# Mask addition of two graph-attention layers moved from VectorE to GpSimd

## Chip, cores and metric

The kernel runs on one core of one Trainium2 chip. Times are microseconds (us) of device time of one execution. Before the change three runs gave 2495.63, 2503.8 and 2506.32, a median of 2503.8. Engines are named PE (TensorE), DVE (VectorE), ACT (ScalarE), POOL (GpSimd) and SP (SyncE, which only issues DMAs here).

## What is computed

Four graph layers over 625 nodes with 768 features and 10000 edges, each layer `x = x + f(relu(layernorm(x)))`, all float32. Layer 0 is a relational graph convolution with 8 edge types, applied twice, layer 1 one with 34 edge types and a graph convolution behind it. Layers 2 and 3 are graph attention, and they alone are touched by the change. Cut to what matters:

```python
# layer 2, twice (heads=8, width 96; then heads=1, width 768); layer 3 once (heads=12, width 64)
e = leaky_relu(al_s[src] + al_d[dst], 0.2)     # one score for each edge and head
m = segment_max(e, dst)
w = exp(e - m[dst])
alpha = w / segment_sum(w, dst)
out = segment_sum(h[src] * alpha, dst)         # 0.2-slope scores, softmax over a node's incoming edges
```

There are thus three attention phases, numbered n = 0, 1 and 2 in the kernel, with 8, 1 and 12 heads.

## The kernel before

The 625 nodes are padded to 640, five groups of 128 (`NG = 5`). Attention is computed densely: for a head, `zt` holds a 640 by 640 matrix of scores as five tiles of 128 source nodes (partitions) by 640 target nodes (elements of a partition). `CT` holds for each pair of nodes the logarithm of the number of edges between them, and -1e30 where there is none. Adding `CT` to the scores before the exponential both masks absent edges and counts repeated ones. `zt`, `rowS` and `rowM` are views of the buffer `arena`, and `CT` and `C` are views of `counts`; the profile uses these two names.

One head's path, tile by tile:

- `maximum` (DVE, L1255) finds the largest score of each target, five passes over 128x640, then four very small steps (L1259 to L1267) make two rows of terms out of it. PE transposes them (L1714), ACT copies them, SP stores them to `terms_d` and loads them back spread over all partitions.
- `z` (ACT, L735) writes a tile of `zt`: row term plus the source's term.
- `leaky` (DVE, L1278) takes the maximum of that and the 0.2-slope branch, in place.
- `masked` (DVE, L1286) adds `CT`, in place.
- `e` (ACT, L743) takes the exponential into `pt` (phase 1: into `h`).
- `one` in `tiles_` (PE, L1731) multiplies the tile by the source rows and sums into PSUM. In phase 1 that is L1764.
- `head_out` (DVE, L1296 to L1300) takes the reciprocal of the sum, and `put` writes the result: L1351 in phase 0; L1397, L1399 and L1401 (`residual`) in phase 2.

Each engine runs its own list in order. In phases 0 and 2 `all_heads` writes DVE's list for two heads at a time: `leaky` of tile i, `masked` of tile i-1, one or two passes of `maximum` for the heads two ahead, and `head_out` of an earlier head at tiles 3 and 8. ACT's list has `z` of tile i+3 ahead of `e` of tile i. `zt` has five tiles, and `z` of a tile waits until `e` has read its buffer five tiles earlier. `pt` has two. `l_ok` counts finished `leaky`, `d_ok` finished `masked`, `p_ok` finished `e`.

POOL's list ends with `gathers(2)`, the indirect loads of layer 1 (L478). In the attention phases it has nothing.

Of the kernel before, what the change touches and what calls it, by code (L numbers as in the profile page):

```python
# [13 lines left out]
ALU = mybir.AluOpType  # L14
# [9 lines left out]
NG = -(-N // P)  # L24
# [22 lines left out]
def gnn_kernel(nc, a, out):  # L47
    ctx = ExitStack()
    with ctx:
# [3 lines left out]
        def sem(name):  # L53
            return ctx.enter_context(nc.semaphore(name))
# [15 lines left out]
        zt = arena[:, 2560:5760].rearrange("p (b n) -> p b n", b=NG)  # L70
# [9 lines left out]
        CT = counts[:, 1]  # L80
# [27 lines left out]
        def edge(shape, dt=F32):  # L108
# [7 lines left out]
            if len(shape) == 3:  # L116
# [80 lines left out]
        S = {n: sem(n) for n in (  # L197
            "x_in edges_in dve_nop w64_in consts vec_ok ln_var ln_std ln_h hT_tp hT_hi hT_lo "
            "w_hi w_lo steps evac pool_idx pool_nop msg_oh agg_pe acc_out "
            "srt_rs srt_ps srt_rhs srt_mm srt_tab cnt_oh cnt_pe k_inv kinv_st w_pr w_done "  # L200
            "key_ok key_tp ov_ok urow_st urow_ok u_zero l_oh l_pe l_ix h_st lix_ok hc_tp hc_hi hc_lo "
            "v_in v_hi v_lo v_mm v_ev "
            "c_oh c_pe ct_tp ct_cp deg_ok deg_sq gcn_y gcn_mm gcn_ev x_ok ln_c ln_cc ct_ln "
            "elu_v elu_m elu_e bd_z bd_tp bd_ok ft_mm ft_ev chain out_st").split()}
# [7 lines left out]
        g_in = [sem(f"g_in{b}") for b in range(GB)]  # L212


        A = [{m: sem(f"{m}_{n}") for m in ("al_ok row_tp row_cp row_st rs0 rd0 rm0 mx mx_ok z_ok l_ok d_ok p_ok o_mm o_ev"
                                           + (" rs1 rd1 rm1 o_r" if n != 1 else "")).split()} for n in range(3)]

        FT_BANK = (0, 4, 6)
        HEADS = ((H2, C2), (1, D), (H3, C3))

# [50 lines left out]
        def _(sp):  # L271
# [117 lines left out]
            def attention(n, v, bias):  # L389
                H, s = HEADS[n][0], A[n]  # L390
                sp.wait_ge(s["row_cp"], 1)
# [48 lines left out]
        def _(pool):  # L440
# [40 lines left out]
            def gathers(phase):  # L481
                with pool.Fori(0, NT // GU) as it:
                    for j in range(GU):
                        gather(it, j, phase)
# [71 lines left out]
                pool.sem_inc(S["pool_nop"], 1)  # L556
            gathers(2)


        @block.scalar  # L560
        def _(act):
# [148 lines left out]
            def rows(n):  # L710

                H, s = HEADS[n][0], A[n]
                act.wait_ge(s["row_tp"], 1)
                act.activation(alT[0:H, :], psf[0:H, 1024:1024 + NP], cp).then_inc(s["row_cp"], 1)

            def head_rows(n, it, j):

                s = A[n]
                hd = 2 * it + j
# [5 lines left out]
            def tiles_(n, out_tile):  # L725
                H, s = HEADS[n][0], A[n]
                act.sem_inc(s["z_ok"], 10)

                def z(it, i):

                    j, t = i // NG, i % NG
                    if t == 0:
                        act.wait_ge(s[f"rd{j % 2}"], 16 * (it + j // 2) + 16)
                    act.wait_ge(s["p_ok"], 10 * it + i + 6)
                    act.activation(zt[:, t, :], rowZ[:, j % 2, :], ACT.Identity,  # L735
                                   bias=al[:, 0, t, ds(2 * it + j, 1)]).then_inc(s["z_ok"], 1)

                def e(it, i):

                    act.wait_ge(s["d_ok"], 10 * it + i + 1)  # L740
                    if H > 1:
                        act.wait_ge(s["o_mm"], 10 * it + i + 1)
                    act.activation(out_tile(i % 2, i % NG), zt[:, i % NG, :], ACT.Exp).then_inc(s["p_ok"], 1)  # L743

                def heads(it, m, last):

                    for i in range(m):
                        if not (last and i + 3 >= m):
                            z(it, i + 3)
                        e(it, i)  # L750
                        if i % NG == 3 and not last:
                            head_rows(n, it + 1, i // NG)
                for i in range(3):
                    z(0, i)
                if H == 1:
                    heads(0, NG, True)
                else:
                    with act.Fori(0, H // 2 - 1) as it:
                        heads(it, 2 * NG, False)
                    heads(H // 2 - 1, 2 * NG, True)  # L760
# [18 lines left out]
            for i in range(2 * NG):  # L779
                g = i % NG  # L780
                act.wait_ge(S["ft_mm"], i + 1)
                src = psf[:, FT_BANK[i % 3] * 512:FT_BANK[i % 3] * 512 + D]
                if i < NG:
# [12 lines left out]
        def _(dve):  # L796
            n_chain = [0]

            def link(ins):

                n_chain[0] += 1
                ins.then_inc(S["chain"], 1)
                dve.wait_ge(S["chain"], n_chain[0])
# [394 lines left out]
            for i in range(2 * NG):  # L1198
                j, cols = i // 2, slice((i % 2) * HALF, (i % 2 + 1) * HALF)
# [21 lines left out]
            def scores(n, v, parts):  # L1221
# [4 lines left out]
                for g, h0, h1, done, value in parts:  # L1226
# [8 lines left out]
                    link(ins)  # L1235
                dve.sem_inc(A[n]["al_ok"], 1)
                dve.sem_inc(S["vec_ok"], 2)
                link(dve.tensor_scalar(al[:, 2, :, 0:H], al[:, 0, :, 0:H], 0.2, None, ALU.mult))

            def maximum(n, it, j, groups):  # L1240

                s = A[n]
                hd = 2 * it + j
# [25 lines left out]
            def leaky(n, it, i):  # L1269
# [4 lines left out]
                if t == 0:  # L1274
# [2 lines left out]
                dve.sem_inc(S["dve_nop"], 1)  # L1277
                dve.scalar_tensor_tensor(zt[:, t, :], rowM[:, j, :], al[:, 2, t, ds(2 * it + j, 1)], zt[:, t, :],  # L1278
                                         ALU.add, ALU.max).then_inc(s["l_ok"], 1)

            def masked(n, it, i):

                s = A[n]
                t = i % NG
                dve.wait_ge(s["l_ok"], 10 * it + i + 11)
                dve.tensor_tensor(zt[:, t, :], zt[:, t, :], CT[:, t, :], ALU.add).then_inc(s["d_ok"], 1)  # L1286

            def head_out(n, it, j, put, steps):

# [12 lines left out]
            def all_heads(n, put, steps, beside=None):  # L1302

                H = HEADS[n][0]

                def pair(it, first, last):
                    for i in range(2 * NG):
                        leaky(n, it, i)
                        if i:
                            masked(n, it, i - 1)  # L1310
                        if i % NG < 3 and not last:
                            maximum(n, it + 1, i // NG, ((0, 1), (2, 3), (4,))[i % NG])
                        if i == 3 and not first:
                            head_out(n, it - 1, 1, put, steps)
                        if i == NG + 3:
                            head_out(n, it, 0, put, steps)
                    masked(n, it, 2 * NG - 1)
                for j in range(2):
                    maximum(n, 0, j, range(NG))
                pair(0, True, False)  # L1320
                with dve.Fori(1, H // 2 - 1) as it:
                    pair(it, False, False)
                pair(H // 2 - 1, False, True)
                if beside:
                    beside()
                head_out(n, H // 2 - 1, 1, put, steps)
# [38 lines left out]
            maximum(1, 0, 0, range(NG))  # L1365
            for t in range(NG):
                leaky(1, 0, t)
                if t:
                    masked(1, 0, t - 1)
            masked(1, 0, NG - 1)  # L1370
            dve.wait_ge(v_in[1], 80)
            link(dve.tensor_tensor(x[:], x[:], vec[:, 1, :].unsqueeze(1).to_broadcast([P, NG, D]), ALU.add))
            dve.sem_inc(S["vec_ok"], 1)
# [34 lines left out]
        def _(pe):  # L1408
# [362 lines left out]
            for i in range(2 * NG):  # L1771
# [3 lines left out]
                for kt in range(KT):  # L1775
                    o = FT_BANK[i % 3] * 512 + P * kt
                    rows_ = slice(P * g, P * (g + 1))
# [29 lines left out]
```

## Time and profile before

| | |
|---|---|
| median of three runs | 2503.8 us |
| the profiled execution | 2495.63 us, span of the trace 2493.9 us |
| PE | 2077.0 us busy (83%) |
| PE weight loads | 1758.0 us (70%) |
| DVE | 1192.5 us (48%) |
| ACT | 695.6 us (28%) |
| POOL | 574.5 us (23%) |
| attention phase 0 | about 2000 to 2107 us of the span |
| attention phase 1 | about 2176 to 2237 us |
| attention phase 2 | about 2280 to 2484 us |

Time is told from the span's start. A busy time is the sum of the engine's instructions. A DVE instruction's record overlaps that of the next by some 0.08 us, so what one costs in a full row of them is read from start to start. In the rows, `x20` is a count of instructions and the brackets at the end of a timeline row hold how long the engine sat idle before it, and what released it. "PEclk" is the granted clock of TensorE as a share of full speed.

### The profile page before, as it was taken

How to read it: one execution, taken by the hardware profiler on the slowest of the kernel's cores; microseconds unless marked ns; L12 is line 12 of the kernel's file. 1: busy time of each engine (PE TensorE's matmuls, PEld its weight loads, DVE VectorE, ACT ScalarE, POOL GpSimd, SP SyncE). 2: the span in 40 equal slices, each digit the busy share in tenths (PEclk: the TensorE clock that was granted, in tenths of full speed). 3: DMA queues.
4: the chain of work that ended last, by engine and by line, in shares of the span. 5: the costliest groups of instructions: out<-in, count | busy, mean ns of one | idle time of the engine just before them, and what ended most of it. 6: DMA issues, size and time to landing. Idle time of an engine off the chain costs nothing.

```text
span 2493.9 us, 35129 instructions
## 1 busy us (share of the span) xinstructions
PE 2077.0 (83%) x10546; PEld 1758.0 (70%) x10547; DVE 1192.5 (48%) x2113; ACT 695.6 (28%) x899; POOL 574.5 (23%) x628
## 2 busy tenths in 40 slices
PE   3999879989998799869999999967989656667875
PEld 3999865458788584458989999964456656636775
DVE  5841222243342362245555555432233689546995
ACT  1222220012222020024444555531010255113553
POOL 0001765610006726602112222104620000000000
PEclk9999999999999799989999999988999866775555
DMA  3456547834455237736877787756740022001211
GB/s 107 153 180 179 166 101 236 263 104 143 142 152 169 65 121 238 253 118 203 256 241 260 259 272 261 255 198 226 256 147 7 11 87 83 17 23 43 64 63 52
DMA packets 206658, 384.94 MB, mean 154 GB/s; under 512 B 19347, under 2 KB 174373, under 8 KB 206590
## 3 DMA queue, kind: packets, MB, share of 16 engines
q1 hardware_dynamic: 173934, 253.16, 31.1%
q0 software_dynamic: 31216, 128.89, 16.9%
q10 hardware_dynamic: 1440, 1.97, 0.2%
q8 instruction: 44, 0.72, 0.1%
q14 instruction: 24, 0.20, 0.0%
HBM read 295.56 MB, written 88.39 MB: 154 GB/s over the span
## 4 chain that ended last, share of the span: by engine, by line
PE 59%; DVE 15%; issue 10%; DMA 8%; another core or an unknown queue 3%; ACT 3%; POOL 1%; DVEq 1%; SPq 0%; POOLq 0%; ACTq 0%
PE ps L1564 38%; PE ps L1472 9%; DMA arena<-U,ixb 3%; DMA arena<-in_L_gnn_W_rel 3%; DVE arena L1255 2%; DVE arena L1278 2%; DVE arena L1286 1%; PE ps L1577 1%; PE ps L1764 1%; PE ps L1690 1%; PE ps L1731 1%; PE ps L1458 1%; PE ps L1456 1%; PE ps L1779 1%
## 5 line engine op out<-in xcount | busy, mean ns | idle before, releaser
L1564 PE MATMUL ps<-w_hi,hT_hi 128*128 128x384 f32 x2172 | 768.9, 354 | 69.4 <-DVE hT_lo L1002 24.2
L1564 PE MATMUL ps<-w_lo,hT_hi 128*128 128x384 f32 x2172 | 740.9, 341 | 2.4 <-issue 2.4
L1564 PE MATMUL ps<-w_hi,hT_lo 128*128 128x384 f32 x2172 | 741.1, 341 | 2.1 <-issue 2.1
L1564 PEld LDWEIGHTS ps<-w_hi,hT_hi 128*128 128x128 f32 x2172 | 420.0, 193 | 85.4 <-issue 47.2
L1564 PEld LDWEIGHTS ps<-w_lo,hT_hi 128*128 128x128 f32 x2172 | 419.7, 193 | 4.7 <-issue 4.6
L1564 PEld LDWEIGHTS ps<-w_hi,hT_lo 128*128 128x128 f32 x2172 | 418.3, 193 | 4.3 <-issue 4.3
L1472 PE MATMUL ps<-arena,onehot 128*128 128x512 f32 x1008 | 352.2, 499 | 40.7 <-issue 18.3
L1472 PEld LDWEIGHTS ps<-arena,onehot 128*128 128x128 f32 x1008 | 183.5, 191 | 210.1 <-issue 200.6
L478 POOL DMA_INDIRECT arena<-U,ixb x252 | 244.1, 969 | 136.1 <-issue 69.1
L1731 PE MATMUL ps<-R,arena 128*128 (+2 forms) x1000 | 211.4, 394 | 62.5 <-ACT arena L743 62.3
L1731 PEld LDWEIGHTS ps<-R,arena 128*128 128x128 f32 x1000 | 201.8, 305 | 78.8 <-issue 76.0
L1030 DVE TENSOR_TENSOR w_lo<-arena,w_hi 128x2304 fp32r<-128x2304 f32 x67 | 171.4, 2558 | 146.0 <-ACT w_hi L626 140.2
L575 ACT ACTIVATE arena<-ps 128x384 f32<-128x384 f32 x160 | 78.0, 491 | 528.4 <-PE ps L1564 395.4
L955 DVE TENSOR_SCALAR onehot<-iota,tab,wgt 128x128 f32<-128x128 f32 x252 | 88.7, 362 | 284.8 <-PE ps L1472 211.1
L838 DVE TENSOR_TENSOR w_lo<-arena,w_hi 128x2304 fp32r<-128x2304 f32 x45 | 114.8, 2556 | 126.7 <-ACT w_hi L568 112.7
L626 ACT ACTIVATE w_hi<-arena 128x2304 fp32r<-128x2304 f32 x67 | 142.6, 2129 | 63.9 <-DMA arena<-in_L_gnn_W_rel 63.9
L464 POOL COPY ixb<-ix 128x6 int32 (+1 forms) x70 | 22.2, 317 | 555.9 <-DMA urow_d<-counts 238.2
L537 POOL COPY lixb<-lidx 128x2 int32 x34 | 35.0, 1029 | 383.4 <-PE ps L1577 352.0
L631 ACT ACTIVATE arena<-ps 128x384 f32<-128x384 f32 x136 | 66.4, 488 | 195.0 <-PE ps L1564 176.3
L1002 DVE SCALAR_TENSOR_TENSOR hT_lo<-ps,hT_hi 128x512 fp32r<-128x512 f32 x102 | 70.1, 687 | 96.3 <-ACT hT_hi L608 96.3
L1417 PE MATMUL ps<-ident,h 128*128 128x128 f32 x210 | 41.7, 363 | 86.9 <-DVE h L822 60.3
L743 ACT ACTIVATE arena<-arena 128x640 f32<-128x640 f32 x100 | 73.4, 734 | 108.0 <-DVE arena L1286 93.2
(226 smaller groups left out, 2117.6 us busy)
## 6 DMA issues: line engine op xcount, KB each, us to landing
arena<-in_L_gnn_W_rel SPq DMA_DIRECT2D x74, 1152.0 KB, 5.9
U<-arena SPq DMA_DIRECT2D x292, 192.0 KB
arena<-in_L_gnn_W SPq DMA_DIRECT2D x36, 1152.0 KB
U<-z SPq DMA_DIRECT2D x28, 864.0 KB
arena<-terms_d SPq DMA_DIRECT2D x42, 320.0 KB, 3.8
arena<-rows_d SPq DMA_DIRECT2D x21, 320.0 KB, 3.6
arena<-in_L_gnn_root SPq DMA_DIRECT2D x4, 1152.0 KB
arena<-U,ixb POOLq DMA_INDIRECT x252
```

The costliest lines, as they stand in the source:

```text
L478: pool.indirect_dma_start(out=gat[:, b, :], out_offset=None, in_=U[0:NP * (R0, R0, R1)[phase], :], in_offset=bass.IndirectOffsetOnAxis(ap= ...
L575: act.activation(dst, ps[:, (o + g) % 2, 0:HALF] if len(dst.shape) == 2 else ps[:, (o + g) % 2, 0:HALF].rearrange("p (h c) -> p h c", h=ds ...
L626: act.activation(w_hi[:, 1 - j], raw[:, 1 - j], cp).then_inc(S["w_hi"], 1)
L631: act.activation(ust[:, TC * j + g, :], ps[:, g, 0:HALF], cp).then_inc(S["evac"], 1)
L743: act.activation(out_tile(i % 2, i % NG), zt[:, i % NG, :], ACT.Exp).then_inc(s["p_ok"], 1)
L838: dve.tensor_tensor(w_lo[:, o % 2], raw[:, o % 2], w_hi[:, o % 2].bitcast(F32), ALU.subtract).then_inc(S["w_lo"], 1)
L955: dve.tensor_scalar(onehot[:, b, :], iota[:, 1:P + 1], tab[:, 1, ds(t, 1)], wgt[:, ph // 2, ds(t, 1)], ALU.is_equal, ALU.mult).then_inc(S[ ...
L1002: dve.scalar_tensor_tensor(hc[j][1][:, 2 * i:2 * i + 2, :], ps[:, 7, :].rearrange("p (k n) -> p k n", k=2), 0.0, hc[j][0][:, 2 * i:2 * i + ...
L1030: dve.tensor_tensor(w_lo[:, 1 - j], raw[:, 1 - j], w_hi[:, 1 - j].bitcast(F32), ALU.subtract).then_inc(S["w_lo"], 1)
L1472: ins = pe.matmul(sums(c0, g), onehot[:, b, :], gat[:, o % GB, c0:c1], start=False, stop=True, skip_group_check=True)
L1564: ins = pe.matmul(acc, l, r[:, j, kt, :], start=(n == 0), stop=(n == 3 * KT - 1))
L1731: ins = pe.matmul(ps[:, 6 + j, (c + 1) * g:(c + 1) * (g + 1)], pt[:, b, P * g:P * (g + 1)], R[:, t, ds((2 * it + j) * (c + 1), c + 1)], st ...
```

## The change

A table `ADD_DVE` says which of the five tiles keep their addition of `CT` on DVE: none in phases 0 and 2, tiles 1 and 3 in phase 1. All others are done by POOL, in a new loop behind its last gather, which waits for `leaky` of the tile (`l_ok`) and counts a new semaphore `q_ok`. ACT's exponential waits for `q_ok` or `d_ok`, by tile. DVE's list loses `masked`; what it keeps in phase 1 stands inside `leaky`. The arithmetic is the same, and so are the buffers.

```diff
+        ADD_DVE = ((), (1, 3), ())
@@ POOL, behind gathers(2)
+            def q_tiles(n):
+                H, s = HEADS[n][0], A[n]
+                def one(it, j, t):
+                    if t in ADD_DVE[n]:
+                        return
+                    pool.wait_ge(s["l_ok"], 5 * (2 * it + j) + t + 11)
+                    pool.tensor_tensor(zt[:, t, :], zt[:, t, :], CT[:, t, :], ALU.add).then_inc(s["q_ok"], 1)
+                if H == 1:
+                    for t in range(NG):
+                        one(0, 0, t)
+                else:
+                    with pool.Fori(0, H // 2) as it:
+                        for j in range(2):
+                            for t in range(NG):
+                                one(it, j, t)
+            pool.wait_ge(S["ct_ln"], 1)
+            for n in range(3):
+                q_tiles(n)
@@ ACT, ahead of the exponential
-                    act.wait_ge(s["d_ok"], 10 * it + i + 1)
+                    j, t = i // NG, i % NG
+                    by_dve = [u for u in range(NG) if u in ADD_DVE[n]]
+                    by_pool = [u for u in range(NG) if u not in ADD_DVE[n]]
+                    if t in ADD_DVE[n]:
+                        act.wait_ge(s["d_ok"], len(by_dve) * (2 * it + j) + by_dve.index(t) + 1)
+                    else:
+                        act.wait_ge(s["q_ok"], len(by_pool) * (2 * it + j) + by_pool.index(t) + 1)
@@ DVE, leaky
                                          ALU.add, ALU.max).then_inc(s["l_ok"], 1)
-
-            def masked(n, it, i):
-
-                s = A[n]
-                t = i % NG
-                dve.wait_ge(s["l_ok"], 10 * it + i + 11)
-                dve.tensor_tensor(zt[:, t, :], zt[:, t, :], CT[:, t, :], ALU.add).then_inc(s["d_ok"], 1)
+                if t - 1 in ADD_DVE[n]:
+                    dve.wait_ge(s["l_ok"], k + 10)
+                    u = zt[:, t - 1, :]
+                    dve.tensor_tensor(u, u, CT[:, t - 1, :], ALU.add).then_inc(s["d_ok"], 1)
@@ DVE, all_heads (and the same in phase 1)
                         leaky(n, it, i)
-                        if i:
-                            masked(n, it, i - 1)
...
-                    masked(n, it, 2 * NG - 1)
```

On DVE, in phase 2, from the last pass of `maximum` to `head_out`, before the change (`ISA` is that pass and the read of its result, L1278 is `leaky`, L1286 is `masked`):

```order
L1278 SCALAR_TENSOR_TENSOR arena<-arena,al 128x640
L1286 TENSOR_TENSOR arena<-arena,counts 128x640
L1255 ISA arena,mxt<-arena,counts 128x640
L1255 ISA mxt 128x1
L1259 TENSOR_TENSOR mz<-mxt,al 128x5
L1261 SCALAR_TENSOR_TENSOR mz<-mz 128x5
L1266 SCALAR_TENSOR_TENSOR mcol<-al,mz 128x5
L1267 TENSOR_TENSOR mcol<-al,mz 128x5
L1278 SCALAR_TENSOR_TENSOR arena<-arena,al 128x640
L1286 TENSOR_TENSOR arena<-arena,counts 128x640
L1296 TENSOR_SCALAR rz<-ps 128x5
```

The same place after it (L1283 is the pass of `maximum`, L1306 is `leaky`):

```order
L1306 SCALAR_TENSOR_TENSOR arena<-arena,al 128x640
L1283 ISA arena,mxt<-arena,counts 128x640
L1283 ISA mxt 128x1
L1287 TENSOR_TENSOR mz<-mxt,al 128x5
L1289 SCALAR_TENSOR_TENSOR mz<-mz 128x5
L1294 SCALAR_TENSOR_TENSOR mcol<-al,mz 128x5
L1295 TENSOR_TENSOR mcol<-al,mz 128x5
L1306 SCALAR_TENSOR_TENSOR arena<-arena,al 128x640
L1321 TENSOR_SCALAR rz<-ps 128x5
```

The two additions between are gone, and nothing else moved. On POOL, the list before ended with its last gathers and a branch to the end:

```order
L478 DMA arena<-U,ixb 128x768
L473 REGISTER_ALU
L478 DMA arena<-U,ixb 128x768
L482 REGISTER_ALU
L482 COMPARE_AND_BRANCH
L49 UNCONDITIONAL_BRANCH
```

After it the loops of the three phases stand there; this is where phase 2's begins (its body has ten additions, five for each head of a pair):

```order
L573 UNCONDITIONAL_BRANCH
L573 ISA
L568 TENSOR_TENSOR arena<-arena,counts 128x640
L567 REGISTER_ALU
L568 TENSOR_TENSOR arena<-arena,counts 128x640
L567 REGISTER_ALU
L568 TENSOR_TENSOR arena<-arena,counts 128x640
L567 REGISTER_ALU
```

The 105 additions are split into 103 on POOL (40, 3 and 60) and 2 on DVE.

## Rows read from the trace of the kernel before

**Rows 1.** The page, chain of work that ended last, by engine.
```profile
PE 59%; DVE 15%; issue 10%; DMA 8%; another core or an unknown queue 3%; ACT 3%; POOL 1%; DVEq 1%; SPq 0%; POOLq 0%; ACTq 0%
```

**Rows 2.** Busy time by stretch: attention phase 0, phase 2.
```profile
core 0: us, PE busy (x) PEld busy (x) DVE busy (x) ACT busy (x) POOL busy (x), PEclk, DMA share, GB/s
2009.00:2107.00 98.00, 74.59 (x395) 68.02 (x395) 94.31 (x186) 62.12 (x89) 0.00 (x0) 0.66 0.20 63
...
2299.00:2484.00 185.00, 141.18 (x621) 132.23 (x621) 156.62 (x319) 92.75 (x132) 0.00 (x0) 0.50 0.20 63
```

**Rows 3.** Who waited for whom, 2299 to 2484 us.
```profile
ACT arena L743 <- DVE arena L1286: 66.0, 40, 2.6
...
PE ps L1731 <- ACT arena L743: 35.8, 29, 8.3
```

**Rows 4.** The same view, 2009 to 2107 us.
```profile
ACT arena L743 <- DVE arena L1286: 27.3, 20, 1.9
```

**Rows 5.** Timeline of DVE, phase 2, one head: start, duration, line, operation.
```profile
2352.13 0.89 DVE L1278 SCALAR_TENSOR_TENSOR arena<-arena,al 128x640 f32<-128x640 f32 x1 [0.34 <-DVE x L1401]
...
2361.99 0.08 DVE L1255 DVE_READ_ACCUMULATOR2_ANT mxt<- 128x1 f32 x1
2362.22 0.17 DVE L1259 TENSOR_TENSOR mz<-mxt,al 128x5 f32<-128x5 f32 x1 [0.15 <-DVE mxt L1255]
...
2363.11 0.88 DVE L1278 SCALAR_TENSOR_TENSOR arena<-arena,al 128x640 f32<-128x640 f32 x1
2363.91 0.82 DVE L1286 TENSOR_TENSOR arena<-arena,counts 128x640 f32<-128x640 f32 x1
2364.65 0.16 DVE L1296 TENSOR_SCALAR rz<-ps 128x5 f32<-128x5 f32 x1
...
2366.32 0.49 DVE L1401 SCALAR_TENSOR_TENSOR x<-kinv,x 128x320 f32 x1
2367.14 0.89 DVE L1278 SCALAR_TENSOR_TENSOR arena<-arena,al 128x640 f32<-128x640 f32 x1 [0.34 <-DVE x L1401]
```

**Rows 6.** Timeline of DVE, phase 0, from one head to the next.
```profile
2046.26 0.88 DVE L1278 SCALAR_TENSOR_TENSOR arena<-arena,al 128x640 f32<-128x640 f32 x1
...
2058.77 0.16 DVE L1296 TENSOR_SCALAR rz<-ps 128x5 f32<-128x5 f32 x1
...
2059.88 0.88 DVE L1278 SCALAR_TENSOR_TENSOR arena<-arena,al 128x640 f32<-128x640 f32 x1
```

**Rows 7.** Timeline of PE, phase 0, ten records to a tile.
```profile
2048.78 4.58 PE L1731 MATMUL ps<-R,arena 128*128 x20
...
2056.36 1.35 PE L1731 MATMUL ps<-R,arena 128*128 x10 [0.91 <-ACT arena L743]
```

**Rows 8.** Timelines of POOL, a small copy alone and beside DVE.
```profile
1089.54 0.19 POOL L537 COPY lixb<-lidx 128x2 int32 x1 [31.44 <-DMA h_d<-h]
...
1172.94 1.43 POOL L537 COPY lixb<-lidx 128x2 int32 x1 [11.19 <-PE ps L1577]
...
921.09 4.21 POOL L464 COPY ixb<-ix 128x6 int32 x1 [38.74 <-DVE ov L990]
```

**Rows 9.** Timelines of DVE at those moments.
```profile
1171.77 2.56 DVE L1030 TENSOR_TENSOR w_lo<-arena,w_hi 128x2304 fp32r<-128x2304 f32 x1 [0.95 <-ACT w_hi L626]
...
920.64 2.54 DVE L838 TENSOR_TENSOR w_lo<-arena,w_hi 128x2304 fp32r<-128x2304 f32 x1
923.11 2.14 DVE L1011 TENSOR_TENSOR R<-R,vec 128x1920 f32<-128x1920 f32 x1
```

**Rows 10.** Two lines of DVE: duration ns min/median/max, first and last start.
```profile
L955 DVE TENSOR_SCALAR onehot<-iota,tab,wgt x252: 338/347/582, 392.8 to 1834.8; 128x128 f32<-128x128 f32 x126
...
L931 DVE TENSOR_TENSOR counts<-counts,arena x14: 414/422/486, 252.2 to 368.8; 128x252 f32<-128x252 f32 x14
```

**Rows 11.** Timelines of POOL and DVE around 1005 us.
```profile
1005.46 0.95 POOL L478 DMA_INDIRECT arena<-U,ixb  x1 [0.31 <-issue]
...
1005.88 0.57 DVE L955 TENSOR_SCALAR onehot<-iota,tab,wgt 128x128 f32<-128x128 f32 x1 [0.96 <-PE ps L1472]
```

**Rows 12.** Timeline of POOL at the start, two fills of memory.
```profile
0.79 0.74 POOL L441 MEMSET x<- 128x768 f32 x1 [0.29 <-POOLq L1797]
1.47 0.20 POOL L442 MEMSET ident<- 128x128 f32 x1
```

More of the change, by code:

```diff
@@ L212, in gnn_kernel @@
         g_in = [sem(f"g_in{b}") for b in range(GB)]
-        A = [{m: sem(f"{m}_{n}") for m in ("al_ok row_tp row_cp row_st rs0 rd0 rm0 mx mx_ok z_ok l_ok d_ok p_ok o_mm o_ev"
+        A = [{m: sem(f"{m}_{n}") for m in ("al_ok row_tp row_cp row_st rs0 rd0 rm0 mx mx_ok q_ok z_ok l_ok d_ok p_ok o_mm o_ev"
                                            + (" rs1 rd1 rm1 o_r" if n != 1 else "")).split()} for n in range(3)]
+        ADD_DVE = ((), (1, 3), ())
         FT_BANK = (0, 4, 6)
@@ L1367, in _ @@
                 leaky(1, 0, t)
-                if t:
-                    masked(1, 0, t - 1)
-            masked(1, 0, NG - 1)
             dve.wait_ge(v_in[1], 80)
```

## The prediction, made before the changed kernel ran

> **What bounds the kernel now.** I read the chain of waits first, then the busy times by stretch, then the waits and the timelines of the two long attention phases. Over the whole span the chain is 59% PE and 15% DVE [rows 1], which says little about this change: most of it is in the layers ahead of attention, and nothing there moves. In the two stretches the change touches the picture turns. DVE is busy 94.31 of 98 us in phase 0 and 156.62 of 185 us in phase 2, POOL not at all, PE 74.59 and 141.18, ACT 62.12 and 92.75 [rows 2]. The waits agree: the exponential on ACT waited 66.0 us for L1286 in phase 2, 27.3 us in phase 0, and PE in turn 35.8 us for the exponential [rows 3, 4]. So DVE sets the pace of a head, and L1286 is the last thing ahead of ACT.
>
> A head takes 2367.14 - 2352.13 = 15.01 us in phase 2 and 2059.88 - 2046.26 = 13.62 us in phase 0 [rows 5, 6]. DVE's share in it, from start to start: leaky 2363.91 - 2363.11 = 0.80, masked 2364.65 - 2363.91 = 0.74, the small steps behind the maximum 2363.11 - 2361.99 = 1.12, the head's output 2367.14 - 2364.65 = 2.49 in phase 2 and 2059.88 - 2058.77 = 1.11 in phase 0. Five leaky and five masked are 7.70, which leaves 15.01 - 7.70 - 1.12 - 2.49 = 3.70 for five passes of the maximum, 0.74 each. It is a full row: nothing in a head is idle on DVE but some tenths inside the small steps.
>
> **What the change removes.** Five times 0.74 = 3.70 us of DVE in each of 20 heads, plus three additions in phase 1. If POOL did them unseen, a head would fall to 11.31 us of DVE work in phase 2 and 9.92 in phase 0.
>
> **What it adds.** 103 additions of 128x640 on POOL, and for each a step from DVE to POOL and on to ACT. The trace has no such operation, so I bound it by POOL's fills [rows 12]. The fill of 768 elements took 0.74 us and that of 128 took 0.20, so 0.84 ns an element and 0.09 us fixed: one stream of 640 elements would be 0.63 us, the low end, since an addition can't do less than write its result. It also reads two operands. If reads and the write ran one after another it would be 0.09 + 3 x 0.54 = 1.71 us, the high end. I take two streams at a time of the three, that is 0.09 + 2 x 0.54 = 1.17, and add 0.13 for the wait and the start that a fill doesn't have, 1.30 us. Both ends stay in the range.
>
> The Trainium skill has a measured price, in GPSIMD Engine Reference, section 3.1: a float32 addition of 2048 elements takes GpSimd 4.497 us. Scaled to 640 that is an estimate of 1.41 us, which would put 103 x 0.11 = 11 us on the sum below; no run here shows it yet.
>
> By itself 5 x 1.30 = 6.5 us of POOL in a head of 11 is no bound. What decides is whether POOL can work while DVE does, and here the trace speaks against the change. POOL's copy of two elements takes 0.19 us when DVE is quiet. Started at 1172.94 it took 1.43, ending at 1174.37, and DVE's subtraction of two SBUF operands ran from 1171.77 to 1174.33 [rows 8, 9]. A copy at 921.09 lasted 4.21 us, to 925.30, across two such operations of DVE in a row, ending at 923.18 and 925.25. POOL waits until the two-operand operation is over. The other way round is there too: L955 takes 0.347 us as a rule and up to 0.582, L931 (two SBUF operands) 0.422 and up to 0.486 [rows 10]. The L955 at 1005.88 with 0.57 us started 0.42 us into a POOL instruction [rows 11]. So the two engines hold something that only one can have.
>
> The Trainium skill, SBUF — State Buffer, section "SBUF: two separate sides", names it: VectorE and GpSimd share a pair of SBUF ports under an exclusive lock, kept for a whole instruction, by VectorE when it has two SBUF inputs, and "the other fully blocks". By that rule, the trace agrees for POOL behind DVE with its 1.43 us; for DVE behind a POOL addition no run here shows it yet.
>
> Leaky, the passes of the maximum, two of the output's three steps in phase 2 (L1399, L1401) and the small steps all read two SBUF operands. So I count a head as those plus POOL's five. In phase 2 DVE has 11.31 us left. Free of the conflict are the output's 2.49 less the two 0.49 us steps, 1.51, and the gaps in the small steps, 1.12 - 4 x 0.17 = 0.44. Contested: 11.31 - 1.95 = 9.36. POOL adds 5 x (1.30 + 0.10) = 7.00, where 0.10 is for handing over, from the 0.04 by which the copies end after DVE, and up to 0.06 by which L931 was lengthened (0.486 - 0.422). Together 16.36, which is 1.35 more than 15.01, times 12 heads = 16 us. In phase 0 the output (PSUM and one small SBUF operand) is all free: 9.92 - 1.11 - 0.44 = 8.37, plus 7.00 = 15.37, which is 1.75 more than 13.62, times 8 = 14 us. In phase 1 three additions of 1.40 take the place of 0.74 in a chain that PE waits for: 2 us. Sum +32 us.
>
> Beside it: ACT has 92.75 us for 12 heads, 7.7 a head, and PE 11.8 a head, both under 16.36, so neither is a bound. The row terms of a head are stored and fetched two heads ahead, with more time than before. No DMA moves, since POOL's loop stands behind its last gather, and nothing is queued behind it on POOL.
>
> Against the profiled execution, 2495.63 + 32 = 2528. That execution was the fastest of three, 8 us under the median of 2503.8; from the median it is 2536, which I forecast.
>
> **The rivals.**
>
> 1. *No conflict that matters; POOL works beside DVE* (faster). For it: five additions need 6.5 us of POOL in a head, and the long blocked copies stand behind an operation of 2.56 us, not behind ones of 0.8. Against it: rows 8 to 11. PE becomes the bound in phase 2 at 141.18 / 12 = 11.8 us a head, so 15.01 - 11.8 = 3.2 x 12 = 38 us go. In phase 0 a tile costs PE 2.29 us at the lower clock and 1.35 at the higher [rows 7], a head 11.5 or 6.8, against DVE's 9.92: 2.1 to 3.7 x 8 = 17 to 30 us go. Together 55 to 68 us, less the time that the last tiles take to drain through one more engine: 2443 to 2455, I say 2450.
> 2. *POOL's hold is short, and the two effects cancel* (no change). A head breaks even where five holds equal what is left: 15.01 - 9.36 = 5.65, or 1.13 each with the hand-over, 1.03 without; in phase 0, 5.25, or 0.95 without. If POOL needs the ports for its reads alone, which may be 1.0 us or less of its 1.3, the time stays at 2504, give or take 12.
> 3. *Nothing overlaps* (slower still). At 921 us POOL lost the race twice in a row. If POOL gets in only when DVE's row of ready work has run dry, the free steps of DVE hide nothing: a head is 11.31 + 7.00 = 18.31 in phase 2, +3.3 x 12 = 40, and 9.92 + 7.00 = 16.92 in phase 0, +3.3 x 8 = 26, with phase 1 +68: 2572. A POOL addition of 1.7 us instead of 1.3 gives about the same, 103 x 0.4 = 41 on top of 32: 2577.
>
> **How the numbers follow.** Forecast 52%, rival 1 22%, rival 2 10%, rival 3 16%. The forecast's own range is 2512 to 2562, a POOL addition of 1.1 to 1.55 us at 10 us a tenth. The sum moves with the unknown price: at 0.63 us it would be 103 x 0.67 = 69 less, on the side of rival 1; there DVE and PE would be the bound before that. Cases of both signs hold most of the chance, so the range that should hold the time 8 times in 10 is wide, 2450 to 2574. A change under 0.5%, 12 us, is about what a measurement of this kernel can't tell from none. Faster by over that: rival 1 and a little of rival 2, 0.24. Within: 0.10. Slower: 0.66.
>
> **What would show it.** The price: POOL's additions in the trace, from start to start, 1.3 to 1.5 us where DVE is idle, and longer in the loop. The conflict: leaky and the passes of the maximum, now 0.88 and 0.82 us in duration, grow by up to one POOL addition, or POOL's records begin with a wait and end 0.04 us behind DVE's. The pace: from leaky to leaky one head on, 16.4 us in phase 2 and 15.4 in phase 0. PE waits for the exponential more than 35.8 us, and the exponential for POOL. The prediction is wrong if DVE's durations stay at 0.88 and 0.82 while POOL's additions run beside them, and a head takes 12 us; its mechanism would be right and its size wrong if a head takes 15 or 18.

## The result, and the profile after

The changed kernel takes 2541.8 us in the median of four runs (2537.2 to 2549.8), the kernel before, on the same chip, 2501.7. The ratio is 1.0165 [1.0135, 1.0196]: slower by 40.1 us, where 32 us, and a time of 2536 us, were forecast. The profiled execution took 2542.5 us, its span is 2540.7 us, and the mean granted clock was 0.871, against 0.885 before.

From the page of the kernel after, the chain by engine and the groups of costs (busy us, mean ns | idle time ahead, and what ended it):

```profile
PE 52%; issue 18%; DVE 9%; POOL 9%; DMA 7%; another core or an unknown queue 2%; ACT 2%; POOLq 0%; SPq 0%; DVEq 0%; ACTq 0%
...
L568 POOL TENSOR_TENSOR arena<-arena,counts 128x640 f32<-128x640 f32 x103 | 206.4, 2016 | 471.4 <-DVE arena L1306 471.4
...
L1283 DVE CUSTOM_DVE_ANT_0 arena<-arena,counts 128x640 f32<-128x640 f32 x105 | 143.5, 1401 | 23.3 <-DMA arena<-rows_d 23.3
...
L1306 DVE SCALAR_TENSOR_TENSOR arena<-arena,al 128x640 f32<-128x640 f32 x105 | 114.1, 1112 | 21.6 <-ACT arena L757 10.3
```

L568 is POOL's new addition, 2.0 us long in the mean. L1283 is the pass of the maximum (L1255 before) and L1306 is leaky (L1278 before). A pass of the maximum takes 1.40 us in the mean, where 0.82 was the duration of each before. Against [rows 1] the chain has gained 8 points of POOL and lost 6 of DVE.

Busy time of the two long phases, one stretch of phase 0 and one of phase 2:

```profile
core 0: us, PE busy (x) PEld busy (x) DVE busy (x) ACT busy (x) POOL busy (x), PEclk, DMA share, GB/s
2016.00:2126.00 110.00, 82.39 (x383) 73.80 (x383) 106.47 (x145) 60.28 (x86) 76.16 (x39) 0.59 0.18 55
2324.00:2513.00 189.00, 140.46 (x599) 128.31 (x599) 178.46 (x255) 93.78 (x133) 117.00 (x59) 0.50 0.17 53
```

Beside [rows 2]: DVE has 64 instructions fewer in a stretch of phase 2 that is 4 us longer (and holds 11.1 heads instead of 12.3), and yet is busy 178.46 us instead of 156.62. The time is not in what it does but in how long its records last, since a record counts the wait for something shared as busy.

Who waited for whom, 2325 to 2513 us (total us, times, longest):

```profile
POOL arena L568 <- DVE arena L1306: 170.8, 41, 101.0
ACT arena L771 <- POOL arena L568: 94.7, 54, 2.8
...
PE ps L1750 <- ACT arena L771: 52.0, 41, 7.7
```

[Rows 3] had 66.0 us of ACT behind DVE's addition and 35.8 us of PE behind ACT. Both have grown, and the engine that ACT waits for is POOL.

One head of phase 2 on DVE, from one leaky of a tile 0 to the next (start, duration, line):

```profile
2387.39 1.71 DVE L1306 SCALAR_TENSOR_TENSOR arena<-arena,al 128x640 f32<-128x640 f32 x2 [0.34 <-DVE x L1420]
2389.01 2.15 DVE L1283 CUSTOM_DVE_ANT_0 arena<-arena,counts 128x640 f32<-128x640 f32 x1
...
2391.10 2.15 DVE L1283 CUSTOM_DVE_ANT_0 arena<-arena,counts 128x640 f32<-128x640 f32 x1
...
2393.18 0.88 DVE L1306 SCALAR_TENSOR_TENSOR arena<-arena,al 128x640 f32<-128x640 f32 x1
2393.98 0.81 DVE L1283 CUSTOM_DVE_ANT_0 arena<-arena,counts 128x640 f32<-128x640 f32 x1
...
2394.72 2.15 DVE L1283 CUSTOM_DVE_ANT_0 arena<-arena,counts 128x640 f32<-128x640 f32 x1
...
2398.58 1.26 DVE L1287 TENSOR_TENSOR mz<-mxt,al 128x5 f32<-128x5 f32 x1 [0.15 <-DVE mxt L1283]
2399.88 0.17 DVE L1289 SCALAR_TENSOR_TENSOR mz<-mz 128x5 f32<-128x5 f32 x1
...
2401.36 0.16 DVE L1321 TENSOR_SCALAR rz<-ps 128x5 f32<-128x5 f32 x1
...
2402.41 1.00 DVE L1418 TENSOR_TENSOR kinv<-kinv,h 128x320 f32<-128x320 f32 x1
...
2404.36 0.89 DVE L1306 SCALAR_TENSOR_TENSOR arena<-arena,al 128x640 f32<-128x640 f32 x1 [0.34 <-DVE x L1420]
```

and POOL in the same head:

```profile
2388.35 4.21 POOL L568 TENSOR_TENSOR arena<-arena,counts 128x640 f32<-128x640 f32 x2 [2.27 <-DVE arena L1306]
2394.13 2.06 POOL L568 TENSOR_TENSOR arena<-arena,counts 128x640 f32<-128x640 f32 x1 [1.57 <-DVE arena L1306]
2397.76 2.05 POOL L568 TENSOR_TENSOR arena<-arena,counts 128x640 f32<-128x640 f32 x1 [1.57 <-DVE arena L1306]
2401.52 1.54 POOL L568 TENSOR_TENSOR arena<-arena,counts 128x640 f32<-128x640 f32 x1 [1.71 <-DVE arena L1306]
```

A head is 2404.36 - 2387.39 = 16.97 us, where it was 15.01 [rows 5]. Five additions left DVE (5 x 0.74 = 3.70). Five DVE instructions grew: three passes of the maximum take 2.09 from start to start instead of 0.74 (+1.35 each), the first small step, of five elements, 2399.88 - 2398.58 = 1.30 instead of 0.21 (+1.09), and the output's second step 1.00 instead of 0.49 (+0.51). The sum closes: 15.01 - 3.70 + 4.05 + 1.09 + 0.51 = 16.96.

The two timelines together show how. POOL's third addition starts at 2394.13 while the pass of 2393.98 runs, and can't go on until that ends at about 2394.72. The next pass, issued at 2394.72, lasts 2.15 - 0.81 = 1.34 us longer: it waits for POOL. POOL's addition ends at 2396.19. Where it doesn't have to wait for DVE, at 2401.52, it takes 1.54. So POOL holds what both need for 1.34 us of its 1.54. These 1.34 us, by which the neighbour on DVE is delayed, are called the hold from here on.

By stage, from a phase's first pass of the maximum to the next phase's (for phase 2 to the end), phase 0 takes 201.5 us instead of 184.5, phase 1 106.4 instead of 103.7, phase 2 230.9 instead of 210.3: together 40.3 us, close to the 40.1 between the medians. The profiled execution has 6.6 us more, ahead of attention, where the program is the same.

The list of phase 0 ends with steps over half of `h` between the last two heads' outputs. DVE before:

```profile
2106.62 2.15 DVE L1342 TENSOR_TENSOR h<-h,vec 128x1920 f32<-128x1920 f32 x1
2108.80 1.36 DVE L1343 TENSOR_SCALAR R<-h 128x1920 f32<-128x1920 f32 x1
```

and after:

```profile
2126.62 3.49 DVE L1364 TENSOR_TENSOR h<-h,vec 128x1920 f32<-128x1920 f32 x1
2130.15 2.57 DVE L1365 TENSOR_SCALAR R<-h 128x1920 f32<-128x1920 f32 x1
```

The addition L1364 has two SBUF operands and grew by 3.49 - 2.15 = 1.34. L1365 takes the minimum of one SBUF operand and a constant, and it grew too, by 2.57 - 1.36 = 1.21, beside the last of POOL's additions of this phase, which ended at 2131.50. So two SBUF operands are not the only way to meet POOL's hold.

### The profile page after: what moved, and what is told of

Its sections match the earlier page's. It is cut to its first block, busy times and chain, and to the rows that moved or that the text cites. A ratio compares the mean times of both kernels' runs of the same rounds, so it can differ in the third digit from the quotient of the medians.

```text
span 2540.7 us, 35267 instructions
## 1 busy us (share of the span) xinstructions
PE 2106.4 (83%) x10546; PEld 1781.6 (70%) x10547; DVE 1231.7 (48%) x2010; ACT 695.8 (27%) x899; POOL 774.1 (30%) x731
## 4 chain that ended last, share of the span: by engine, by line
PE 52%; issue 18%; DVE 9%; POOL 9%; DMA 7%; another core or an unknown queue 2%; ACT 2%; POOLq 0%; SPq 0%; DVEq 0%; ACTq 0%
PE ps L1583 32%; PE ps L1491 12%; POOL arena L568 6%; POOL counts L495 3%; DMA arena<-in_L_gnn_W_rel 2%; DMA arena<-U,ixb 2%; PE ps L1596 1%; PE ps L1709 1%; PE ps L1477 1%; PE ps L1475 1%; PE ps L1436 1%; DVE w_lo L866 1%; DVE counts L917 1%; DMA x<-in_x 1%
## 5 line engine op out<-in xcount | busy, mean ns | idle before, releaser
L568 POOL TENSOR_TENSOR arena<-arena,counts 128x640 f32<-128x640 f32 x103 | 206.4, 2016 | 471.4 <-DVE arena L1306 471.4
L1750 PE MATMUL ps<-R,arena 128*128 (+2 forms) x1000 | 223.9, 406 | 86.8 <-ACT arena L771 86.8
L1750 PEld LDWEIGHTS ps<-R,arena 128*128 128x128 f32 x1000 | 210.1, 314 | 109.0 <-issue 100.2
L1283 DVE CUSTOM_DVE_ANT_0 arena<-arena,counts 128x640 f32<-128x640 f32 x105 | 143.5, 1401 | 23.3 <-DMA arena<-rows_d 23.3
L538 POOL COPY lixb<-lidx 128x2 int32 x34 | 25.7, 756 | 394.9 <-PE ps L1596 362.4
L1306 DVE SCALAR_TENSOR_TENSOR arena<-arena,al 128x640 f32<-128x640 f32 x105 | 114.1, 1112 | 21.6 <-ACT arena L757 10.3
L653 ACT ACTIVATE arena<-ps 128x384 f32<-128x384 f32 x136 | 66.3, 487 | 202.3 <-PE ps L1583 178.2
```

The costliest lines, as they stand in the source:

```text
L568: pool.tensor_tensor(zt[:, t, :], zt[:, t, :], CT[:, t, :], ALU.add).then_inc(s["q_ok"], 1)
L1283: dve.tensor_tensor_reduce(mx_scr[g % 3], rowS[:, j, :], C[:, g, :], 1.0, -3.0e38, ALU.add, ALU.max, mxt[:, j, g:g + 1]).then_inc(s["mx"], 1)
L1750: ins = pe.matmul(ps[:, 6 + j, (c + 1) * g:(c + 1) * (g + 1)], pt[:, b, P * g:P * (g + 1)], R[:, t, ds((2 * it + j) * (c + 1), c + 1)], st ...
```

## The experiments

Three kernels put one extra operation of POOL into the kernel *before*, a hundred times, released by leaky as the change's additions are, and with nobody waiting for it. What they cost is then the conflict alone. Two more take away one of leaky's SBUF operands, two change the order on DVE, one moves only one tile's addition, and the last puts together what was learned.

**A write that reads nothing.**

```diff
+ in phases 0 and 2, on POOL, for each tile:
+     pool.wait_ge(s["l_ok"], 5 * (2 * it + j) + t + 11)
+     pool.memset(oh_w, 0.0).then_inc(s["w_ok"], 1)     # 128x1280 f16, unused memory
```

> The kernel before, with its mask additions on DVE, and 100 extra fills on POOL beside them in phases 0 and 2 (each writes 128x1280 float16 of unused memory, about 1.2 us, and reads nothing from SBUF), started by leaky like the moved additions. No engine waits for them. Theory A (exclusion: a DVE instruction with two SBUF operands and a POOL instruction that reads SBUF can't run together, and each waits for the whole of the other): no change, within 6 us of 2502, and leaky and the passes of the maximum keep 0.88 and 0.82 us, if it is the read side alone that is shared. Theory A2 (any POOL instruction on SBUF excludes DVE): each fill stretches a DVE instruction by about 1 us, 100 x 1.1 less what hides, +60 to +100 us. Theory B (no exclusion; the addition is merely slower on POOL and its result comes later): no change.

Measured: 1.000 [0.9971, 1.0028]. POOL's fill and DVE's pass of the maximum (ns min/median/max):

```profile
L572 POOL MEMSET oh_s<- x100: 1164/1164/1165, 2030.2 to 2484.2; 128x1280 f16 x100
...
L1274 DVE CUSTOM_DVE_ANT_0 arena<-arena,counts x105: 812/818/826, 2014.6 to 2456.8; 128x640 f32<-128x640 f32 x105
```

A hundred instructions of 1.164 us beside two-operand instructions of DVE, and neither ever grew by more than 0.01 us. POOL being busy, its semaphores and its writes cost DVE nothing. The Trainium skill (SBUF — State Buffer, section "SBUF: two separate sides") has it that a VectorE operation with two SBUF inputs contends only with a GpSimd operation that reads SBUF. The trace agrees, with 1.164 us of fill and 0.82 us of maximum side by side. The same section has the lock kept for the whole instruction, as the prediction cites it, and there the traces differ and decide: POOL's hold is 1.34 us of a record of 1.54 above, and 0.51 us of one of 0.92 in the next run.

**One operand read.** The same kernel with

```diff
-     pool.memset(oh_w, 0.0)
+     pool.tensor_copy(oh_w.bitcast(F32), C[:, t, :])   # 128x640 f32
```

> The kernel before with 100 extra copies on POOL of 128x640 float32 (one operand read from SBUF, into unused memory), as in the run with extra additions, where the time rose by 103 us and each blocked DVE instruction grew by 1.33 us. Theory A with the read port as what is shared: one operand instead of two is read in about half the time, so a hold of 0.6 to 0.75 us, and the rise is a good half of that of the additions less the same hidden part: about +40 us (30 to 60). Theory A3 (a POOL instruction that reads holds on for its whole run, whatever it reads): the hold is as long as the copy's record, 0.7 to 1.2 us, +50 to +90 us. Theory B: no change.

(The run with extra additions that it speaks of is the next one below, which was made first.)

Measured: 1.0166 [1.0131, 1.0201], +37.7 us. The same view:

```profile
L1274 DVE CUSTOM_DVE_ANT_0 arena<-arena,counts x105: 810/821/1333, 1998.4 to 2475.8; 128x640 f32<-128x640 f32 x105
...
L572 POOL COPY oh_s<-counts x100: 923/992/1396, 2014.1 to 2506.8; 128x640 f32<-128x640 f32 x100
```

A copy holds DVE up by 1.333 - 0.821 = 0.51 us, less than the 0.6 to 0.75 expected, and its own record lasts at least 0.92. The fill, with the same bytes written, cost nothing.

**Two operands read.** The same with `pool.tensor_tensor(oh_w.bitcast(F32), C[:, t, :], CT[:, t, :], ALU.add)`.

> The kernel before, with 100 extra additions of 128x640 float32 on POOL in phases 0 and 2 (C plus CT into unused memory), started by leaky. Their result is used by nobody, and nothing waits for them. Theory A: DVE's head of 15.01 us has 13.06 us of two-operand work and POOL's five holds of 1.34 + 0.1 = 7.2 us, so a head takes about 20.3 us in phase 2 (+5.3 x 12 = 63 us) and 19.3 in phase 0 (+5.7 x 8 = 45 us): +108 us, near 2610; leaky, masked and the maximum show durations up to 0.82 + 1.34 = 2.15 us. Theory B: nothing waits for the additions, so the time stays at 2502 within 6 us.

Measured: 1.0421 [1.0381, 1.0460], +102.6 us, 1.03 us for each addition. The same view:

```profile
L1274 DVE CUSTOM_DVE_ANT_0 arena<-arena,counts x105: 808/822/2162, 2009.8 to 2549.8; 128x640 f32<-128x640 f32 x105
...
L572 POOL TENSOR_TENSOR oh_s<-counts x100: 1727/1797/2204, 2025.4 to 2589.4; 128x640 f32<-128x640 f32 x100
```

The hold is 2.162 - 0.822 = 1.34 us. It is the hold of the change, though the record here is 1.727 us at the least, longer than the 1.54 there: DVE pays the hold and not the record. Nothing, 0.51, 1.34 for no, one, two operands read: the price is in POOL's reads. This is what the change pays, in a kernel from which nothing was taken.

**Leaky with one SBUF operand, in the changed kernel.** ACT copies the row that leaky reads into a part of PSUM that attention leaves unused, once per head.

```diff
+ act.activation(psM(j), rowM[:, j, :], cp).then_inc(s["m_ps"], 1)     # once per head
- dve.scalar_tensor_tensor(zt[:, t, :], rowM[:, j, :], al..., zt[:, t, :], ...)
+ dve.scalar_tensor_tensor(zt[:, t, :], psM(j), al..., zt[:, t, :], ...)
```

> The changed kernel (additions on POOL), with the row operand of leaky copied once a head into PSUM by ACT, so that leaky reads one SBUF operand instead of two. ACT's extra 0.7 us a head is in its idle time. Theory A: leaky (5 x 0.80 = 4.0 us a head) no longer conflicts and keeps 0.82 to 0.88 us, while the maximum and the small steps still stretch. Contested in phase 2: 9.36 - 4.0 + 7.2 = 12.6 us, with PE at 11.8 a head: about 13 us a head against 16.96 now, -48 us; in phase 0 8.37 - 4.0 + 7.2 = 11.6 against 15.44, -31 us at most, PE at 9.3 to 11.5. Together 60 to 80 us under the changed kernel's 2542: 2460 to 2480, so faster than the kernel before by 20 to 40 us. Theory B: the route of a tile through DVE, POOL and ACT is as long as it was, so it stays at 2542 within 10 us, or a little longer for the copy.

Measured: 1.0117 [1.0070, 1.0164], a miss (0.98 to 0.99 was expected). First the durations of leaky (L1313) and the maximum (L1290), ns min/median/max; then DVE and POOL in one stretch of phase 2:

```profile
L1313 DVE SCALAR_TENSOR_TENSOR arena<-ps,al,arena x105: 872/876/886, 2033.4 to 2506.1; 128x640 f32<-128x640 f32 x105
...
L1290 DVE CUSTOM_DVE_ANT_0 arena<-arena,counts x105: 806/822/2158, 2017.7 to 2480.4; 128x640 f32<-128x640 f32 x105
```

```profile
2394.19 0.87 DVE L1313 SCALAR_TENSOR_TENSOR arena<-ps,al,arena 128x640 f32<-128x640 f32 x1
2394.99 0.81 DVE L1290 CUSTOM_DVE_ANT_0 arena<-arena,counts 128x640 f32<-128x640 f32 x1
...
2395.73 2.15 DVE L1290 CUSTOM_DVE_ANT_0 arena<-arena,counts 128x640 f32<-128x640 f32 x1
```

```profile
2395.14 2.04 POOL L571 TENSOR_TENSOR arena<-arena,counts 128x640 f32<-128x640 f32 x1 [1.57 <-DVE arena L1313]
```

The mechanism held: no leaky of 105 grew. The gain did not come, since I had not followed the order. POOL's addition is released by the end of a leaky, and what stands behind a leaky is the maximum, whose operands are both in SBUF: the addition of 2395.14 falls on the passes of 2394.99 and 2395.73. A leaky that contends with nothing is no cover if it never runs while POOL adds. Heads went from 16.96 to 16.35 us in phase 2, and from 15.44 to 14.45 in phase 0.

**The same copy in the kernel before**, without POOL's additions.

> The kernel before (additions on DVE) with the same copy of leaky's row operand into PSUM: the control for the copy itself. POOL is idle here, so both theories say no change, within 6 us of 2502, if a PSUM operand costs DVE as much as an SBUF one (0.82 against 0.88 us in duration; if start to start falls from 0.80 to 0.75, 100 x 0.05 = 5 us faster).

Measured: 1.0032 [1.0009, 1.0054], slightly slower. Heads stayed as they were (15.0 us from output to output in phase 2); the two phases start 1.5 to 2 us later, because the copy stands ahead of the first z and waits for its row. So the copy costs some 0.3% by itself, and what it gains beside POOL is the conflict's.

**The order, on top of the copy.** One pass of the maximum behind each leaky, where two, two and one stood behind the first three.

```diff
-   if i % NG < 3 and not last:
-       maximum(n, it + 1, i // NG, ((0, 1), (2, 3), (4,))[i % NG])
+   if not last:
+       maximum(n, it + 1, i // NG, (i % NG,))
```

> The additions on POOL, leaky's row operand in PSUM, and in addition one pass of the maximum behind each of the five leaky instead of two, two and one behind the first three. With the operand in PSUM alone leaky kept 0.88 us, but a POOL addition starts when leaky ends, so it fell on the maximum: a head went only from 16.96 to 16.35 us. In the new order each POOL addition waits for one pass of the maximum and then runs beside the next leaky (0.80 of its hold of 1.34). Theory A: a tile costs 0.74 + 1.39 = 2.13 us, five 10.7, the small steps 1.1 with one hold in them, the output 2.5 with one addition under it: 13.3 to 13.9 us a head in phase 2, 12.2 to 12.8 in phase 0, so 20 to 35 us under the kernel before of the same chip. Theory C (the POOL route's own delay bounds the head, not the exclusion): 16 us or more a head, as without the new order.

Measured: 0.9981 [0.9960, 1.0002], where the changed kernel has 1.0165: the loss is gone, the gain of 20 to 35 us isn't there. DVE in phase 2:

```profile
2374.82 0.87 DVE L1313 SCALAR_TENSOR_TENSOR arena<-ps,al,arena 128x640 f32<-128x640 f32 x1
2375.62 1.36 DVE L1290 CUSTOM_DVE_ANT_0 arena<-arena,counts 128x640 f32<-128x640 f32 x1
...
2376.91 0.87 DVE L1313 SCALAR_TENSOR_TENSOR arena<-ps,al,arena 128x640 f32<-128x640 f32 x1
2377.71 1.36 DVE L1290 CUSTOM_DVE_ANT_0 arena<-arena,counts 128x640 f32<-128x640 f32 x1
```

POOL at the same time:

```profile
2374.17 6.31 POOL L571 TENSOR_TENSOR arena<-arena,counts 128x640 f32<-128x640 f32 x3
```

Its additions stand one behind the other, each waiting for a pass to end. Now POOL's hold lies beside the leaky of the next tile, and only what is left of it, 1.34 - 0.80 = 0.54, shows in the pass behind: 0.82 + 0.54 = 1.36. The heads of phase 0, 12.7 us, came as expected. Those of phase 2, 14.4 to 14.8, did not reach 13.3 to 13.9: with the last pass of the maximum later in the head, PE's transposition of its result waits, and ACT in its fixed order behind it. From the waits between 2301 and 2462 us:

```profile
ACT arena L748 <- PE ps L1740: 40.4, 10, 4.6
PEld ps L1740 <- DVE mcol L1302: 27.2, 10, 3.4
```

That is ten times 4.0 us of ACT in phase 2.

**The order alone**, in the changed kernel, with leaky's two SBUF operands.

> The changed kernel with the new order of the maximum alone, leaky's row operand in SBUF as before: the control for the order. Theory A: leaky, the maximum and POOL's addition all exclude each other, so the sum of a head is the same in any order: 16.5 to 17.2 us a head in phase 2, no more than 5 us from the changed kernel (about 1.6% over the kernel before). Theory C: if the order helped by itself, the head falls to 14 us here too.

Measured: 1.0119 [1.0098, 1.0140], where some 1.6% was expected. Heads 16.8 and 15.2 us, against 16.96 and 15.44; the growth moved from the maximum to leaky:

```profile
2406.60 0.82 DVE L1283 CUSTOM_DVE_ANT_0 arena<-arena,counts 128x640 f32<-128x640 f32 x1
...
2407.35 2.16 DVE L1306 SCALAR_TENSOR_TENSOR arena<-arena,al 128x640 f32<-128x640 f32 x1
```

The intervals of 1.0117 and 1.0119 both overlap that of 1.0165, so these ratios don't say how much each edit brings. The traces say more, one profiled execution each. From the first pass of the maximum to the end, attention takes 498.6 us in the kernel before, 538.8 in the changed one, 519.9 with the copy (18.9 less), 534.4 with the order (4.4 less, about what its heads give) and 494.3 with both. Each alone leaves a loss; together they take off 44.5, nearly twice the sum of the two.

**Only tile 3 to POOL**, in the kernel before.

```diff
+        ADD_POOL = ((3,), (), (3,))
```

> The kernel before, with one addition of five on POOL, that of tile 3 in phases 0 and 2, whose place on DVE is followed by the head's output: in phase 2 1.06 us of instructions that read PSUM and not two SBUF operands, in phase 0 1.1 us. Theory A: the hold of 1.34 + 0.05 us blocks DVE for 0.3 us in both, against 0.74 us of DVE that go: 0.4 us a head less, 20 heads, 8 us faster (0.3%), a head at 14.6 in phase 2. A head's latency has POOL's 1.5 us in it once. Theory D (any POOL addition costs the same wherever it stands, a fifth of the changed kernel's 40 us): 8 us slower.

Measured: 0.9982 [0.9965, 0.9999], about 4 us where I had expected 8. Beside the head's output this addition is mostly hidden, here POOL and then DVE:

```profile
2405.98 2.05 POOL L567 TENSOR_TENSOR arena<-arena,counts 128x640 f32<-128x640 f32 x1 [12.83 <-DVE arena L1296]
```

```profile
2406.97 0.49 DVE L1417 TENSOR_TENSOR kinv<-ps,rz 128x320 f32<-128x320 f32 x1
2407.61 0.78 DVE L1419 TENSOR_TENSOR kinv<-kinv,h 128x320 f32<-128x320 f32 x1
```

It starts behind an instruction of DVE, holds until about 2407.9, and costs the output's second step 0.78 - 0.49 = 0.29, against the 0.74 that left. Heads of phase 2 average 14.72 instead of 15.01, not the 0.45 less that these two figures give; what takes the rest isn't known. That the addition costs the same wherever it stands, and the kernel 8 us more, is refuted.

**All that helps, together.** From the changed kernel: the copy to PSUM in phases 0 and 2, now made at tile 3 of the head before, one pass behind each leaky, tile 4's addition and all of phase 1's back on DVE, and the row transposition one tile later on PE and ACT.

```diff
-        ADD_DVE = ((), (1, 3), ())
+        ADD_DVE = ((4,), tuple(range(NG)), (4,))
@@ PE
-                            if t == 2:
+                            if t == 3:
                                 head_rows(n, it + 1, j)
```

> The changed kernel with four edits: leaky takes the row operand from PSUM (ScalarE copies it there) in phases 0 and 2, one pass of the maximum stands behind each leaky, GpSimd adds the mask for tiles 0 to 3 only while VectorE keeps tile 4's and all of phase 1's, and the head's row transposition stands one tile later in both in-order lists, PE's and ScalarE's. Theory (GpSimd's addition holds the shared ports for 1.34 us; a one-SBUF-operand leaky of 0.80 lies beside it, what is left, 0.54, delays the next pass): a head of phase 2 is 4 x (0.80 + 1.36) + 0.80 + 0.74 + 0.74 + 1.12 + 1.7 = about 13.7 us against 15.0 before, and one of phase 0 about 12.3 against 13.6, so some 1.3 x 20 = 26 us under the kernel before, less a few for the copies ahead of each phase: 22 us faster, ratio 0.991. The rival, that these gains are eaten by latency between four engines as in x6_psum_order, says no difference from that run: ratio 0.998, heads of 14.5 and 12.7 us.

Measured: 2485.1 us against 2498.3, 0.9951 [0.9928, 0.9973]. Heads take 13.76 us in phase 2 and 12.08 in phase 0, where I had 13.7 and 12.3. In phase 2 that is partly luck. The head from 2362.37 to 2376.13 has three stretched passes and two plain ones, 5.35 us from start to start, where I had four and one, 6.18; its small steps take 0.91 instead of 1.12; and its output, which I put at 1.7, takes 2.78, with its second step stretched from 0.49 to 0.77:

```profile
2370.16 0.15 DVE L1341 TENSOR_SCALAR rz<-ps 128x5 f32<-128x5 f32 x1
...
2371.22 0.77 DVE L1443 TENSOR_TENSOR kinv<-kinv,h 128x320 f32<-128x320 f32 x1
...
2372.94 0.88 DVE L1323 SCALAR_TENSOR_TENSOR arena<-ps,al,arena 128x640 f32<-128x640 f32 x1 [0.33 <-DVE x L1445]
```

ACT's wait for the transposition is gone from the head of the waits (2296 to 2449 us), where its largest are now:

```profile
ACT arena L774 <- DVE arena L1331: 20.2, 9, 2.5
ACT arena L774 <- POOL arena L571: 18.0, 27, 1.3
```

Phase 0 is 6.3 us shorter than before (178.2), phase 2 11.8 us (198.5). Of this 18, some 4 us came back ahead of attention in the profiled execution. I had expected 22 us and a ratio of 0.991, which lies outside the interval; the medians differ by 13.3. The heads came out and their number was wrong: 20 heads times 1.3 counts the first and last of each phase, which have another make-up. The whole interval lies below 1; the gain itself is about the 0.5% that a measurement of this kernel can tell from none. No run has this order with all additions on DVE, so what part of the 0.5% is owed to POOL's help isn't shown.

## Why the prediction was right, and where its sizes were off

**What bounds the kernel: right.** DVE's list sets a head and everything around it follows; the sum of its records closes the head of 16.97 us to 0.01.

**The price of one addition.** I put 1.30 us for POOL's addition and 0.10 for handing over, 1.40 together. Alone it is 1.54 (the shortest of 103 records has 1.532), above the 1.3 to 1.5 that I named for the trace; the hold that DVE sees is 1.34. I made the record 0.24 too short and let DVE pay all of it and more, where it pays the hold. The two errors nearly cancel, which is luck: 5 x (1.40 - 1.34) = 0.30 us too much a head. The estimate of 1.41 us, scaled from the figure in the Trainium skill (GPSIMD Engine Reference, section 3.1), is nearer to the 1.54 than mine, and would have given 43 us against 40 measured; that it lands nearer is partly luck, as the record isn't what is paid.

**What the free steps of DVE hide: the step that failed in phase 2.** I let all of the 1.95 us that need no second SBUF operand lie beside POOL's additions. The five additions cost DVE 4.05 + 1.09 + 0.51 = 5.65 us, out of 5 x 1.34 = 6.70: 1.05 us were hidden, by the rows 1.34 - 0.51 = 0.83 beside the output's first steps and 1.34 - 1.09 = 0.25 in the gap at the small steps. The output's last free 0.34 us, and the gaps later in the small steps, hid nothing: no addition was ready then. Free time counts only where the other engine has work at that moment. Against my 16.36: -0.30 for the hold, +0.90 for the cover, 16.96. In phase 0 I counted 1.55 hidden and the head of 15.44 has 6.70 - (15.44 - 9.92) = 1.18: +0.37 and -0.30, so 15.37 came out at 15.44.

**From heads to the sum.** Forecast +14, +2 and +16 us; measured +17.0, +2.7 and +20.6. In phase 2, 12 x 1.96 = 23.5 from the heads, of which the part behind the last leaky gave back 3.0; in phase 0, 8 x 1.82 = 14.6, and 2.5 more behind the last leaky. The 2.5 are L1364 and L1365, 1.34 + 1.21 = 2.55, steps that I had put at nothing. The 3.0 lie in DVE's wait for PE at the last output, which began 8.85 us after the last leaky before (2471.29 - 2462.44) and 5.75 after it now (2518.09 - 2512.34); what shortened it I haven't tried. The count of heads is rougher than it looks, too: only in front of the last pair does a head grow by 1.8 or 2.0, and the last three steps from output to output in phase 2, which have no pass of the maximum, changed by +0.7, +1.2 and -1.5. The phase-1 term was right in kind and 0.7 short.

**The rivals.** 1, no conflict: the passes of 2.15 us beside three of a head's five additions refute it, and x1_write shows what a POOL without the conflict looks like, 1.000. 2, a short hold: it needed 1.03 to 1.13 us or less, and the hold is 1.34. It is less than the record, as this rival said, but by 0.2 of 1.54. 3, POOL gets in only when DVE's list runs dry: the addition of 2394.13 got in between two passes that stood ready one behind the other, and a head took 16.97, not 18.31. Its other half, that the free steps hide little, is near to what happened. The copy of 921 us [rows 8], on which it rested, stayed a single case.

**The cause is shown from both sides.** Added by itself, POOL's work costs by its reads (0, 0.51, 1.34 us); set beside a leaky that has one SBUF operand, 0.80 of the 1.34 went, as the 1.36 of the maximum shows. Nobody waits for POOL in the three runs with added work, so POOL's slower results, the other way in which the move could cost time, are not needed for the loss.

## What to carry to other kernels

Before an instruction is moved from VectorE to GpSimd, count the SBUF operands on both sides: an operation of GpSimd that reads SBUF is paid by VectorE with a hold that grows with the operands read (here 1.34 us for an addition that took VectorE 0.74) wherever the VectorE instruction beside it has two. Here it paid only when something outside the conflict stood in VectorE's list just when GpSimd was released; so give the neighbour an operand in PSUM, and order the list so that this neighbour comes next. One SBUF operand is no guarantee, as L1365 shows (2.57 us instead of 1.36): look at the durations. And read the cost from the neighbours' durations, not from the moved instruction: busy time on an engine with fewer instructions is the sign.

## What the runs showed of the hardware beyond this

- A write by POOL alone (1.16 us, 128x1280 f16) doesn't hold DVE's two-operand passes up at all; a copy of 128x640 holds them up 0.51 us of a record of 0.92 or more, an addition 1.34 of 1.54. The hold goes with the operands read, and ends about 0.13 us before the record does (2396.19 against 2394.72 + 1.34 = 2396.06).
- What is shared passes to POOL after one DVE instruction, even if the next one is ready: 2.15 = 0.81 + 1.34 in each stretched pass above, whereas the copy of 921 us [rows 8] had waited for two. What made that one wait isn't settled.
- The size of the DVE instruction doesn't matter: the small step of five elements, 0.17 us, took 1.26, and the addition of 1920 elements, 2.15 us, took 3.49.
- An instruction of DVE with one SBUF operand and constants, L1365, was held up as well (1.36 to 2.57 us), whereas leaky with one operand in SBUF and one in PSUM never was (105 of 105 at 872 to 886 ns).
